# A transformer layer on eight cores: the second normalized input transposed by DMA, x tiles and feed-forward weights loaded earlier

**Profiler page.** How to read it: one execution, slowest core, us unless ns; L and a number is a source line. 1 busy time by engine, 2 the same in 40 slices (tenths; PEclk the granted TensorE clock), 3 DMA queues, 4 the chain that set the end, 5 groups by cost and what they waited for, 6 DMA issues and landing times.

```text
span 1660.6 us, 27326 instructions; the slowest of 8 cores (1648.8 to 1660.6 us)
## 1 busy us (share of the span) xinstructions
PE 1575.1 (95%) x9216; PEld 762.7 (46%) x9216; DVE 581.9 (35%) x1411; ACT 584.2 (35%) x1740; POOL 107.6 (6%) x127
## 2 busy tenths in 40 slices
PE   5489999999999986899999999999999999999998
PEld 2145555555554543444444444444444444444443
DVE  1137676776775674411211111111111111111111
ACT  3268787787886774410110110110110110110110
POOL 3001111111211110000000000000000000000000
PEclk9789999999999998999999999999999999999999
DMA  9937979777685687252102102102102102102001
GB/s 180 182 83 155 175 160 204 163 180 162 174 196 110 158 228 242 100 218 88 39 1 89 39 1 89 39 1 89 39 1 89 39 1 89 38 1 89 14 1 51
DMA packets 121734, 165.87 MB, mean 100 GB/s; under 512 B 73728, under 2 KB 81920, under 8 KB 119808
## 3 DMA queue, kind: packets, MB, share of 16 engines
q1 hardware_dynamic: 106368, 136.86, 28.5%
q0 software_dynamic: 15232, 27.27, 11.6%
HBM read 140.51 MB, written 69.21 MB: 126 GB/s over the span
## 4 chain that ended last, share of the span: by engine, by line
PE 88%; DMA 5%; SPq 4%; ACT 1%; issue 1%; DVE 0%; POOL 0%; ACTq 0%; DVEq 0%; POOLq 0%
PE pD L591 20%; PE pG L509 20%; PE pU L509 19%; PE pJ L457 17%; PE pF L499 6%; DMA WkS<-WkT 2%; SPq L337 2%; PE pT L476 2%; PE pS L467 1%; PE pX L436 1%; DMA d_V<-Vn 1%; SPq L273 1%; PE pO L486 1%; DMA xr<-x 1%; SPq L288 0%
## 5 line engine op out<-in xcount | busy, mean ns | idle before, releaser
L674 ACT ACTIVATE sg<-pG 128x512 bf16<-128x512 f32 x185 | 110.5, 597 | 802.5 <-PE pG L509 802.4
L509 PE MATMUL pG<-x2s,wgu 128*128 128x512 bf16 x1536 | 365.2, 381 | 11.9 <-ACT sg L674 10.9
L509 PE MATMUL pU<-x2s,wgu 128*128 128x512 bf16 x1536 | 363.8, 380 | 0.0
L591 PE MATMUL pD<-wds,hT 128*128 128x512 bf16 x1536 | 332.8, 379 | 0.0
L799 DVE SCALAR_TENSOR_TENSOR hT<-pU,sg 128x512 bf16<-128x512 f32 x185 | 127.8, 691 | 497.2 <-PE pU L509 497.2
L509 PEld LDWEIGHTS pG<-x2s,wgu 128*128 128x128 bf16 x1536 | 150.1, 98 | 193.3 <-issue 15.9
L591 PEld LDWEIGHTS pD<-wds,hT 128*128 128x128 bf16 x1536 | 150.3, 98 | 181.2
L509 PEld LDWEIGHTS pU<-x2s,wgu 128*128 128x128 bf16 x1536 | 150.3, 98 | 180.3 <-issue 1.8
L660 ACT ACTIVATE A<-pS,nmx 128x128 bf16<-128x128 f32 x512 | 180.0, 379 | 39.2 <-DVE nmx L746 38.4
L457 PE MATMUL pJ<-xnT,WqS 128*128 128x512 bf16 x512 | 123.7, 386 | 28.3 <-ACT QT L648 27.7
L842 DVE SCALAR_TENSOR_TENSOR yt<-pD,yt 128x512 f32<-128x512 f32 x64 | 44.2, 691 | 287.3 <-PE pD L591 287.3
(11 more groups left out here) (46 smaller groups left out, 839.8 us busy)
## 6 DMA issues: line engine op xcount, KB each, us to landing
xr<-x SPq DMA_DIRECT2D x34, 512.0 KB, 6.2
d_x<-xr SPq DMA_DIRECT2D x32, 512.0 KB, 8.2
yt<-d_x SPq DMA_DIRECT2D x32, 512.0 KB, 3.2
y<-yt SPq DMA_DIRECT2D x32, 512.0 KB, 4.1
xt<-x SPq DMA_DIRECT2D x30, 512.0 KB, 6.8
d_wgu<-wgu POOLq DMA_DIRECT2D x24, 512.0 KB, 9.6
wgu<-d_wgu SPq DMA_DIRECT2D x24, 512.0 KB, 16.8
V<-d_V SPq DMA_DIRECT2D x8, 1024.0 KB, 9.5
```

The costliest lines, as they stand in the source:

```text
L509: mm = t.matmul(bank[:], wgu[h][:, part, j * 128:(j + 1) * 128], x[:, :, j * 128:(j + 1) * 128], start=(j == 0), stop=(j == 7))
L591: mm = t.matmul(pD[n % 4][:], hT[k][:, tb * 128:(tb + 1) * 128], wds[k // 4][:, k % 4, half * 512:(half + 1) * 512], start=(k == 0), stop= ...
L674: a.activation(sg[i % 2][:], bank[:], AF.Silu, bias=0.0, scale=DEQ).then_inc(s_silu, 1)
```

**Old kernel.**

| what | before |
|---|---|
| median of 3 runs (lowest to highest) | 1658.0 us (1657.79 to 1661.99) |
| the profiled execution, its own time | 1662.13 us |
| its span on the slowest core | 1660.6 us |
| spans of the eight cores | 1648.8 to 1660.6 us |
| mean granted clock of the cores | 0.981 to 0.984 |
| TensorE busy | 1575.1 us, 95% |
| VectorE, ScalarE busy | 581.9 us, 584.2 us |
| transposes of `xn` into `pX`, both kinds | 512, in 64 groups of 8 |
| `pX` copied to `xn2s` by ScalarE | 32, median 1012 ns each |
| longest wait of TensorE, in the first 130 us | 24.1 us, at the q group of stripe 0 |
| VectorE in the same stretch, waiting for `xt` loads | 68.1 us in 7 waits |

**Reference program.**

```python
def reference(x, Wq, Wk, Wv, Wfc, w_gate, w_up, w_down):   # x [4, 8192, 1024] f32
    n = layernorm(x)                      # no scale, no shift
    Q, K, V = [(n @ W.T).reshape(4, 8192, 16, 64) for W in (Wq, Wk, Wv)]
    p = softmax(einsum('bshd,bstd->bsht', Q, K) / 8)   # over the 16 heads of one position
    x = x + einsum('bsht,bstd->bshd', p, V).reshape(4, 8192, 1024) @ Wfc.T
    n = layernorm(x)
    g, u = n @ (w_gate / 127).T, n @ (w_up / 127).T    # hidden 3072
    return x + (silu(g) * u) @ (w_down / 127).T
```

**Modification.** Kind 2 no longer passes through TensorE and ScalarE: GpSimd writes the normalized tile to `xn2s`, it is stored row by row to a DRAM tensor of 4096 x 1024, and one transposing DMA for each stripe loads 512 rows of it as `x2`, [128, 8, 512]. The load of the first stripe is issued in slot (6, 1), that of the second in (7, 7). Of x, tiles 0 to 4 have five buffers of their own (`xt`, and `xr`, which is otherwise for the residual), and tiles 4 to 8 are all issued ahead of the V stores of stripe 0. The first 20 weight tiles of the feed-forward part are loaded two to a slot, from (6, 4) to (7, 5), where all 20 were issued in (7, 0) and (7, 1). 16 hidden tiles, not 14, are computed within the attention slots, beginning in (7, 0) and not in (7, 2). ScalarE takes the silu ahead of the layer norm's statistics in a slot, and in the opening its statistics of x tiles 6 to 8 follow the q evictions. Semaphore counts follow.

```diff
     d_x1 = nc.dram_tensor("d_x1", [S_OWN, DM], F32).ap()
-    d_xn2 = nc.dram_tensor("d_xn2", [NT, 128, 1024], BF16).ap()
+    d_xn2 = nc.dram_tensor("d_xn2", [S_OWN, DM], BF16).ap()
...
-    def ln_tr_at(s, k):
-        if k % 2:
-            m = 4 * (s + 2) + (k - 1) // 2
-            return (1, m) if m < NT else None
-        m = 4 * (s - 1) + k // 2
-        return (2, m) if k and 0 <= m < NT else None
+    def xT_at(s, k):
+        m = 4 * (s + 2) + (k - 1) // 2
+        return m if k % 2 and m < NT else None
...
+        def x_buf(m):
+            if m < 9:
+                return ((xt[0], None), (xt[1], None), (xr[0], None), (xr[1], None),
+                        (xr[2], None), (xt[0], 0), (xt[1], 1), (xr[0], 2), (xr[1], 3))[m]
+            return xt[(m + 1) % 2], m - 4 if m < 11 else m - 2
         def v_buf(s, b):
             if s == 0 and b >= 2:
-                return xn2s[b - 2][:].rearrange("p a b -> p (a b)")
+                return xn2s[b - 2][:]
             return Vn[b % 2][:]
...
         wgu = [fb(f"wgu{h}", [128, 2, 1024]) for h in range(20)]
-        x2 = [fb(f"x2s{i}", [128, 4, 1024]) for i in range(2)]
+        x2 = [fb(f"x2s{i}", [128, 8, 512]) for i in range(2)]
         hT = [fb(f"hT{h}", [128, 512]) for h in range(16)]
...
-        EARLY = 14
+        EARLY = 16
+        WGU_AT = [(6, 4), (6, 5), (6, 7), (6, 8), (7, 0), (7, 1), (7, 2), (7, 3), (7, 4), (7, 5)]
-            n = (s - 7) * 9 + k - 2
+            n = (s - 7) * 9 + k
             return (n % 2, n // 2 * 2) if 0 <= n < EARLY else (None, None)
...
                         sy.wait_ge(s_up, 24 * (s - 1))
-                    for i in range(4):
-                        sy.dma_start(x2[s % 2][:, i], d_xn2[4 * s + i]
-                                     ).then_inc(s_x2[s % 2], 16)
+                    sy.dma_start(x2[s % 2][:], d_xn2[s * 512:(s + 1) * 512, :],
+                                 transpose=True).then_inc(s_x2[s % 2], 16)
...
                 def load_x(m):
-                    if m in (2, 3):
-                        sy.dma_start(xr[m - 2][:],
-                                     x_in[m * 128:(m + 1) * 128, :]).then_inc(s_xf, 16)
-                        return
-                    if m >= 4:
-                        sy.wait_ge(s_xn, ln_no[1, m - 4 if m < 6 else m - 2] + 1)
-                    sy.dma_start(xt[m % 2][:],
-                                 x_in[m * 128:(m + 1) * 128, :]).then_inc(s_xl[m % 2], 16)
+                    buf, before = x_buf(m)
+                    if before is not None:
+                        sy.wait_ge(s_xn, ln_no[1, before] + 1)
+                    sy.dma_start(buf[:], x_in[m * 128:(m + 1) * 128, :]).then_inc(
+                        s_xf[m] if m < 9 else s_xl[(m + 1) % 2], 16)
                         sy.wait_ge(s_x1st[m % 3], 16 * (m // 3))
-                    elif m < 2:
-                        sy.wait_ge(s_xn, ln_no[1, m + 2] + 1)
+                    else:
+                        sy.wait_ge(s_xn, ln_no[1, (7, 8, 4)[m]] + 1)
                     rows = x_in[m * 128:(m + 1) * 128, :].rearrange("(i w) d -> w i d", w=16)
...
                 def store_xn2(m):
-                    sy.wait_ge(s_xTev, ln_no[2, m] + 1)
-                    sy.dma_start(d_xn2[m], xn2s[m % 2][:]).then_inc(s_x2st[m % 2], 16)
+                    sy.wait_ge(s_xn, ln_no[2, m] + 1)
+                    sy.dma_start(d_xn2[m * 128:(m + 1) * 128, :], xn2s[m % 2][:]).then_inc(s_x2st[m % 2], 16)
...
                 sy.wait_ge(s_w[3], 16)
-                load_x(4)
-                load_x(5)
+                for m in range(4, 9):
+                    load_x(m)
                 for b in range(4):
                     store_v(0, b)
-                load_x(6)
                 load_v2(0)
-                for m in range(7, 11):
+                for m in (9, 10):
                     load_x(m)
...
                             store_xn2(m)
-                    if (s, k) == (7, 0):
-                        sy.wait_ge(s_pj, 24 * 8)
+                    if (s, k) == (6, 1):
+                        load_x2(0)
                         sy.wait_ge(s_wgu, 16 * 24)
-                        load_x2(0)
-                        for h in range(12):
-                            load_wgu(h)
-                    if (s, k) == (7, 1):
-                        sy.wait_ge(s_S, 2 * 56)
-                        for h in range(12, 20):
-                            load_wgu(h)
+                    if (s, k) in WGU_AT:
+                        h = 2 * WGU_AT.index((s, k))
+                        if h < 12:
+                            sy.wait_ge(s_pj, 24 * 7 + 8 * (h // 4 + 1))
+                        else:
+                            sy.wait_ge(s_S, 2 * 56)
+                        load_wgu(h)
+                        load_wgu(h + 1)
+                    if (s, k) == (7, 7):
                         load_x2(1)
...
             def _(t):
-                def transposes(n, kind, m):
-                    t.wait_ge(s_xn, n + 1)
-                    t.wait_ge(s_xTev, n)
+                def transposes(m):
+                    t.wait_ge(s_xn, ln_no[1, m] + 1)
+                    t.wait_ge(s_xTev, m)
                     for j in range(8):
-                        mm = t.transpose(pX[:, j, :], xn[n % 3][:, j * 128:(j + 1) * 128],
+                        mm = t.transpose(pX[:, j, :], xn[m % 3][:, j * 128:(j + 1) * 128],
                                          ident[:])
...
                         rstd(m + 1)
-                    evict_xT(m, 1, m)
-                for q in range(14):
+                    evict_xT(m)
+                for q in range(16):
                     evict_qkv(q)
                 rstd(4)
-                evict_qkv(14)
                 rstd(5)
-                evict_qkv(15)
-                rstd(6)
                 for i in range(4):
                     evict_qkv(16 + 2 * i)
-                    if i < 2:
-                        rstd(7 + i)
                     evict_qkv(17 + 2 * i)
-                    evict_xT(4 + i, 1, 4 + i)
+                    if i < 3:
+                        rstd(6 + i)
+                    evict_xT(4 + i)
                 for s, k in SLOTS:
...
                     gp.wait_ge(s_stat, n + 1)
-                    if n >= 3:
-                        gp.wait_ge(s_xT, n - 2)
-                    if kind == 1:
-                        src = xr[m - 2] if m in (2, 3) else xt[m % 2]
-                    else:
-                        src = xr[m % 3]
-                    gp.tensor_scalar(xn[n % 3][:], src[:], nm[i][:, 0:1], rs[i][:, 0:1],
+                    if kind == 1 and m >= 3:
+                        gp.wait_ge(s_xT, m - 2)
+                    if kind == 2:
+                        gp.wait_ge(s_v2l[0], 16)
+                        if m >= 2:
+                            gp.wait_ge(s_x2st[m % 2], 16 * (m // 2))
+                    dst = xn[m % 3] if kind == 1 else xn2s[m % 2]
+                    src = x_buf(m)[0] if kind == 1 else xr[m % 3]
+                    gp.tensor_scalar(dst[:], src[:], nm[i][:, 0:1], rs[i][:, 0:1],
                                      ALU.add, ALU.mult).then_inc(s_xn, 1)
```

More of the change, by code:

```diff
@@ L156, in build_program @@
         xn = [sb(f"xn{i}", [128, 1024]) for i in range(3)]
-        xn2s = [sb(f"xn2s{i}", [128, 8, 128]) for i in range(2)]
+        xn2s = [sb(f"xn2s{i}", [128, 1024]) for i in range(2)]
         A = [sb(f"A{i}", [128, 8, 128]) for i in range(2)]
@@ L219, in build_program @@
         s_w = [s_(f"w{i}") for i in range(8)]
+        s_xf = [s_(f"xf{i}") for i in range(9)]
         s_xl = [s_(f"xl{i}") for i in range(2)]
-        s_xf = s_("xf")
         s_mask = s_("mask")
@@ L413, in _ @@
                     sy.wait_ge(s_x2st[i], 16 * 16)
-                sy.wait_ge(s_xT, 2 * NT)
+                sy.wait_ge(s_xT, NT)
                 sy.wait_ge(s_T, NU)
@@ L444, in qkv @@
                         t.wait_ge(s_w[q // 4], 16)
-                    t.wait_ge(s_xTev, ln_no[1, 4 * s + 3] + 1)
+                    t.wait_ge(s_xTev, 4 * s + 4)
                     if q >= 2:
@@ L509, in hidden @@
                         mm = t.matmul(bank[:], wgu[h][:, part, j * 128:(j + 1) * 128],
-                                      x[:, :, j * 128:(j + 1) * 128],
+                                      x[:, j],
                                       start=(j == 0), stop=(j == 7))
@@ L517, in early @@
                         if i < 2:
-                            t.wait_ge(s_x2[0], 64)
+                            t.wait_ge(s_x2[0], 16)
                             t.wait_ge(s_pjev, 24 * 8)
@@ L527, in _ @@
                 for m in range(4):
-                    transposes(m, 1, m)
+                    transposes(m)
                 for q in range(16):
@@ L533, in _ @@
                     qkv(17 + 2 * i)
-                    transposes(4 + i, 1, 4 + i)
+                    transposes(4 + i)
                 for s, k in SLOTS:
@@ L550, in _ @@
                         early(phase, tile + 1, 1)
```

(36 more changed lines are left out.)

**After the run.** Run time went down by 3.6%.

| | before | after |
|---|---|---|
| median | 1658.58 us (1657.79 to 1661.99, 4 runs) | 1599.54 us (1598.44 to 1600.09, 4 runs) |
| ratio | | 0.9639, 95% interval 0.9623 to 0.9656 |
| span of the profiled execution, slowest core | 1660.6 us | 1597.9 us |
| mean granted clock of the cores | 0.981 to 0.984 | 0.995 to 0.998 |
| TensorE busy | 1575.1 us | 1539.1 us |

The kernel is 59.0 us faster (1658.58 - 1599.54), where 45 us were forecast.

What follows compares the result with a forecast made beforehand. TensorE was taken to bound most of attention, except from 40 to 110 us and between 600 and 645 us. Three terms, 12 + 16 + 17 = 45 us, gave 1613 us, range 1598 to 1634.

Steps and rivals of the forecast that it cites:

- The transposes: In attention, 32 groups of eight transposes leave TensorE at 0.45 us each: 14.4 us, about 12 where TensorE is bound.
- The opening: At the start, x tiles issued ahead of V stores end TensorE's 24 us wait; stores queue behind 1.5 MB more: 16 us.
- The end of attention: Weight tiles not in one burst, hidden tiles in stripe 7's two empty slots, x load not behind 10 MB: 17 us.
- busier DMA engines in stripe 6: In stripe 6 of attention, a little of the gain is lost to busier DMA engines; no separate size given.
- The feed-forward part: After attention, the matmuls stay and the DMA engines have room for a transposing load; no gain counted.
- The feared way to a slower kernel: Transposing load blocks sync queue or DMA engines, delaying V stores and y traffic: some 8 us per stripe, 1680 us; slower 0.05.

**Why the prediction was right, and where its sum fell short.**

The direction and the range were right, the sum was 14 us short: 45 us were forecast in three terms, 12 us for the transposes that leave TensorE, 16 us for the x tiles loaded earlier in the opening and 17 us for the end of attention, and 59.0 us were measured. The three mechanisms hold. Two sizes were too small: the opening's, and the end's, which left out one of the loads that moved.

**The main cause** is that TensorE no longer stands still at two places, and that it is rid of 32 groups of transposes where it is busy; the rest of the kernel kept these gains. With one part put back at a time the kernel took 20.5 us longer for the opening, 17.0 us for the burst of weight loads (with two fewer hidden tiles computed early), and 13.3 us for the transposes. With the loads of `x2` in the burst as well, the cores took about 6 us more on their mean. That sums to some 57 of the 58.4 us that the change gained beside these kernels.

**The transposes** were forecast at 0.45 us for a group of eight, 32 groups, 12 of 14.4 us on the bound. With them alone put back on TensorE the kernel took 13.3 us longer. Set unit of scores against unit of scores, its lead over the kernel before stayed flat from stripe 2 into stripe 6, where the change's grew by 0.45 us for each group. The step was right, and the 32 copies by ScalarE, 1.0 us each, were hidden, as said.

**The opening** was forecast at 16 us: TensorE's wait of 24 us goes, and 8 us are taken off for V stores that queue behind 1.5 MB more. With the opening alone put back the kernel took 20.5 us longer, and the 24 us wait returned. The 8 us were sized well: the first unit of scores starts 28.7 us earlier, and 7.9 us are given back by the third unit, in waits for evictions of V, which wait for these stores. The gross gain was mis-sized, 24 us for 28.7. The term counted the wait and not the slow clock around it. From 40 to 80 us the granted clock rose from 0.78 to 0.96, and TensorE worked 31.11 us there for 17.26. How much of the 4.7 us is clock no run separates.

**The end of attention** was forecast at 17 us for three things: 20 weight tiles no longer loaded in a burst, hidden tiles in two empty slots, and an x tile not behind 10 MB. In the kernel before, VectorE stood 16.1 us for that residual x tile, which landed 14.1 us after its issue where the next three took 4.5 to 4.7 us; TensorE idled with it and lost its clock (0.70 granted from 635 to 645 us). With the burst put back and two fewer early tiles the kernel took 17.0 us longer, and TensorE's wait was back, 13.5 us long, so what the term named was sized well. That was in part luck: the three idle times of 3.6, 4.4 and 9.1 us sum to 17.1 us already, so the slow clock that the forecast names as well was given no size beyond the little taken off elsewhere. On the mean of eight cores the spread weight loads give 13.1 us of the end and the filled slots 3.6 to 4.0 us. The slowest core keeps less of the latter, since it then waits 2.1 us for a weight tile; with 14 early tiles alone put back the kernel took 3.2 us longer, in intervals that reach past zero.

The step that failed is what the term left out, the loads of `x2`. With them in the burst as well, a transposing load held the sync queue for 19.2 us ahead of the residual x tile, and the kernel's cores took about 6 us more on their mean. This was seen with transposing loads; what the four plain ones of before cost in their burst no run shows alone. The transposes, too, were worth more in these slots than elsewhere, 5.5 to 5.9 us on the mean of eight cores for 8 groups, where 0.45 us each would be 3.6.

The forecast also took a little off for busier DMA engines in stripe 6. Between 550 and 600 us they were busier, with a share of 0.96 for 0.59, and TensorE did not wait for it: busy 49.18 of these 50 us. Earlier in the stripe there is a price: around the first load of `x2` a stretch takes 12.8 us on the mean of the cores, where it takes 9.3 us with that load put back into the burst.

The trace of the profiled core overstates the gain. About 7 us of its lead are two jumps in stripes 2 and 6, which are there with the transposes put back as well. At the second, the profiled core of the kernel before took 16.1 us and its seven others 9.1 to 11.3. It was the slowest core and had the most of such waits, so this is chance.

**The feed-forward part** was forecast as unchanged, and it is: 911.5 us before and 911.4 us after from the first to the last weight load of its down groups. The feared way to a slower kernel, a transposing load that blocks the sync queue for tens of microseconds and delays V stores, did not come in the feed-forward part: six of the loads fall there, at a DMA share of 0.15, held the queue 5.1 to 5.7 us and landed after 7.2 to 9.1 us. But it is real where DMA is busy. In stripe 6 it delayed V stores, at some 4 us, and behind a burst of weight loads one held the queue for 19.2 us; the change avoids this by where it issues them.

**What to carry to other kernels.**

Follow a wait back through the in-order queues on both sides. TensorE's 9 us wait for a copy was VectorE's 16 us wait for a residual tile, and that was a sync queue which had just been given 10 MB, most of it not needed yet; a burst of prefetch costs the small load behind it, not the prefetched data. Look at that load twice, when it is issued and when it lands: behind plain loads it was issued in time and landed late (15.8 us), behind a transposing load it was issued 19 us late and landed in 5.7 us. To size a hole, add the slow clock after it to the idle time, and compare two traces by the time at which each unit of work starts: a lead that stays flat, grows slot by slot or jumps tells which of several changes in one kernel is at work, and one run with each part put back then confirms it. Do this on all cores: on the slowest ones alone, two filled slots looked worthless and a stretch that had become slower looked 4.8 us faster.

**What the runs showed of the hardware.**

The transposing load. All eight of them in the kernel after, by duration on the sync queue in ns (min, median, max), and then from issue to landing:

```profile
L294 SPq DMA_TRANSPOSE x2s<-d_xn x8: 5105/5450/6033, 498.9 to 1349.0; - x8
...
DMA to landing us min/median/max: 7.2/8.8/9.1
```

The queue is held for 5.45 us by one instruction, where each of the four plain loads of before took a median of 0.42 us; whatever stands behind it in that queue waits. With the DMA engines full it is held for longer: 19.22 us behind 20 weight loads of 512 KB, in the kernel that had these loads in the burst. The Trainium skill says in "Advanced Engine Details and Errata", section "X-Bar Transpose (TRN2)", that transposing DMAs are as fast as regular ones. This case's trace shows them somewhat slower: in the feed-forward part a transposing load of 1 MB landed 7.2 to 9.1 us after its issue, and the four plain loads of the same data in the kernel before took 5.7 to 6.7 us from the first issue to the last landing. The 350 to 400 GB/s that the same section expects are not seen with one load at a time: 1.05 MB in 8.8 us is 119 GB/s. The packets under 512 bytes rose from 73,728 to 106,240.
